# Addressing rows in bytes on SyncE, with one more column fetched and stored by it, in a graph layer kernel

## What was changed

Each partition's node numbers are multiplied by 128, the bytes of a row, on VectorE (`src_far`, `scat_far`), and SyncE's DMAs address `x` and `out` as flat arrays of bytes. SyncE fetches eight columns of source rows and stores five, and loads 32 numbers at a time, where it loaded 28 and 24. GpSimd has a column less of each. The bound that GpSimd's scatters check against is put into a register once. ScalarE issues the last node store before the edge group in which it was issued so far. Some small tiles share memory with `hte`.

```diff
-    SINGLE = 7
+    SINGLE = 8
     SINGLE0 = C - SINGLE
-    AT_ONCE = 4
-    STORED = 4
-    STORED_AT_ONCE = 6
+    AT_ONCE = 32
+    STORED = 5
+    STORED_AT_ONCE = 32
+    ROW_BYTES = 4 * F
+    POOL0 = STORED
...
+    x_bytes = x.rearrange("n f -> (n f)").bitcast(u8)
+    out_bytes = out.rearrange("n f -> (n f)").bitcast(u8)
...
+        w_all = [hte[0][:, a:b] for a, b in ((0, HF), (HF, 2 * HF), (2 * HF, 2 * HF + F))]
+        attn_all = hte[0][:, 2 * HF + F:3 * HF + F]
...
-                for i, v in enumerate(nodes):
-                    p, j = q * AT_ONCE + i // SINGLE, SINGLE0 + i % SINGLE
-                    sp.dma_start(ends[p:p + 1, 0, j, :], x[ds(v, 1), :]).then_inc(s_single, 16)
+                for e, v in enumerate(nodes, e0):
+                    p, j = e // SINGLE, SINGLE0 + e % SINGLE
+                    sp.dma_start(ends[p:p + 1, 0, j, :].bitcast(u8), x_bytes[ds(v, ROW_BYTES)]).then_inc(s_single, 16)
...
-                for i, v in enumerate(nodes):
-                    p, j = p0 + i // STORED, i % STORED
-                    sp.dma_start(out[ds(v, 1), :], base[p:p + 1, j, :], bounds_check="skip_entire_dma").then_inc(s_single_scat, 16)
+                for e, v in enumerate(nodes, e0):
+                    p, j = e // STORED, e % STORED
+                    sp.dma_start(out_bytes[ds(v, ROW_BYTES)], base[p:p + 1, j, :].bitcast(u8), bounds_check="skip_entire_dma"
+                                 ).then_inc(s_single_scat, 16)
...
+            largest = pool.to_reg(N - 1)
+
             def store_rows(idx, of):
                 nc.gpsimd.indirect_dma_start(out, bass.IndirectOffsetOnAxis(ap=idx, axis=0), of, None,
-                                             bounds_check=N - 1, oob_is_err=False).then_inc(s_scat, 16)
+                                             bounds_check=largest, oob_is_err=False).then_inc(s_scat, 16)
...
-                    for j in range(max(c0 + c, STORED), c0 + c + m):
+                    for j in range(max(c0 + c, POOL0), c0 + c + m):
...
-            act.wait_ge(s_sorted, 1)
-            act.wait_ge(s_src[1], 16 * IDX_DMAS[1])
-            act.dma_start(src_single.rearrange("(p c) w -> p (c w)", c=SINGLE), src_idx[:, SINGLE0:C]).then_inc(s_single_idx, 16)
+            act.wait_ge(s_far, 1)
+            act.dma_start(src_single.rearrange("(p c) w -> p (c w)", c=SINGLE), src_far[:]).then_inc(s_single_idx, 16)
...
                 t = third_with(g)
+                if m == M:
+
+                    node_store(m - 1)
                 act.wait_ge(s_ecent, g + 1)
...
-                if m - 1 < M:
+                if m < M:
                     node_store(m - 1)
-                if m < M:
                     node_square(m)
...
+            dve.wait_ge(s_src[1], 16 * IDX_DMAS[1])
+            V.tensor_scalar(src_far[:], src_idx[:, SINGLE0:C], float(ROW_BYTES), None, ALU.mult).then_inc(s_far, 1)
             dve.wait_ge(s_border, 16)
...
             step(V.tensor_scalar(scat_idx[:], moved, float(NOWHERE), None, ALU.add))
+            step(V.tensor_scalar(scat_far[:], moved[:, 0:POOL0], float(NOWHERE), float(ROW_BYTES), ALU.add, ALU.mult))
```

More of the change, by code:

```diff
@@ L104, in gnn_kernel @@
     assert M - MBEFORE <= NG - 2
+    u8 = mybir.dt.uint8
+    x_bytes = x.rearrange("n f -> (n f)").bitcast(u8)
+    out_bytes = out.rearrange("n f -> (n f)").bitcast(u8)
     x_n = x.rearrange("(p n) f -> p n f", p=PN)
@@ L133, in gnn_kernel @@
         w1_blocks = sb("w1_blocks", [P, G * F])
-        w_all = [sb(f"w_all{i}", [P, w.shape[1]]) for i, w in enumerate((W2s, W2d, W1))]
         ones = sb("ones", [P, P], bf16)
@@ L139, in gnn_kernel @@
         bias_parts = sb("bias_parts", [P, NB], bf16)
-        attn_all = sb("attn_all", [P, HF])
         eps = sb("eps", [P, 1])
@@ L162, in gnn_kernel @@
         single_idx = sb("single_idx", [1, EP * SINGLE], i32)
+        src_far = sb("src_far", [EP, SINGLE], i32)
+        scat_far = sb("scat_far", [EP, POOL0], i32)
         fix_f = sb("fix_f", [EP, 2])
@@ L316, in gnn_kernel @@
         s_single_idx = sem("s_single_idx")
+        s_far = sem("s_far")
         s_again = sem("s_again")
@@ L506, in _ @@
             sp.wait_ge(s_single_idx, 32)
-            for q in range(EP // AT_ONCE):
-                n = AT_ONCE * SINGLE
+            for e0 in range(0, EP * SINGLE, AT_ONCE):
+                e1 = min(e0 + AT_ONCE, EP * SINGLE)
                 _, nodes = nc.values_load_multi_w_load_instructions(
-                    single_idx[0:1, q * n:(q + 1) * n], engines=[mybir.EngineType.SP], min_val=0, max_val=N - 1,
+                    single_idx[0:1, e0:e1], engines=[mybir.EngineType.SP], min_val=0, max_val=(N - 1) * ROW_BYTES,
                     skip_runtime_bounds_check_because="src has nodes of x")
-                for i, v in enumerate(nodes):
-                    p, j = q * AT_ONCE + i // SINGLE, SINGLE0 + i % SINGLE
-                    sp.dma_start(ends[p:p + 1, 0, j, :], x[ds(v, 1), :]).then_inc(s_single, 16)
+                for e, v in enumerate(nodes, e0):
+                    p, j = e // SINGLE, SINGLE0 + e % SINGLE
+                    sp.dma_start(ends[p:p + 1, 0, j, :].bitcast(u8), x_bytes[ds(v, ROW_BYTES)]).then_inc(s_single, 16)
             sp.wait_ge(s_row, 1)
-            sp.dma_start(scat_single.rearrange("(p c) w -> p (c w)", c=STORED), scat_idx[:, 0:STORED]).then_inc(s_single_idx, 16)
+            sp.dma_start(scat_single.rearrange("(p c) w -> p (c w)", c=STORED), scat_far[:, 0:STORED]).then_inc(s_single_idx, 16)
             sp.wait_ge(s_single_idx, 48)
@@ L523, in _ @@
                 sp.wait_ge(s_store[b], 32 * len(range(b, M, XB)))
-            for p0 in range(0, EP, STORED_AT_ONCE):
-                e0, e1 = p0 * STORED, min(p0 + STORED_AT_ONCE, EP) * STORED
+            for e0 in range(0, EP * STORED, STORED_AT_ONCE):
+                e1 = min(e0 + STORED_AT_ONCE, EP * STORED)
                 _, nodes = nc.values_load_multi_w_load_instructions(
-                    single_idx[0:1, e0:e1], engines=[mybir.EngineType.SP], min_val=0, max_val=N - 1,
+                    single_idx[0:1, e0:e1], engines=[mybir.EngineType.SP], min_val=0, max_val=(N - 1) * ROW_BYTES,
                     skip_runtime_bounds_check_because="a DMA to NOWHERE is skipped")
-                for i, v in enumerate(nodes):
-                    p, j = p0 + i // STORED, i % STORED
-                    sp.dma_start(out[ds(v, 1), :], base[p:p + 1, j, :], bounds_check="skip_entire_dma").then_inc(s_single_scat, 16)
+                for e, v in enumerate(nodes, e0):
+                    p, j = e // STORED, e % STORED
+                    sp.dma_start(out_bytes[ds(v, ROW_BYTES)], base[p:p + 1, j, :].bitcast(u8), bounds_check="skip_entire_dma"
+                                 ).then_inc(s_single_scat, 16)
             sp.wait_ge(s_single_scat, 16 * EP * STORED)
@@ L620, in _ @@
                     pool.wait_ge(s_row, FIRST3[t] + i + 1)
-                    for j in range(max(c0 + c, STORED), c0 + c + m):
+                    for j in range(max(c0 + c, POOL0), c0 + c + m):
                         store_rows(scat_idx[:, j:j + 1], base[:, j, :])
-            pool.wait_ge(s_scat, 16 * (C - STORED + 2))
+            pool.wait_ge(s_scat, 16 * (C - POOL0 + 2))
         @block.scalar
@@ L629, in _ @@
             for dest, w in zip(w_all, (W2s, W2d, W1)):
-                act.dma_start(dest[:], bass.AP(tensor=w.tensor, offset=w.offset, ap=[[0, G], [w.shape[1], F], [1, w.shape[1]]])
+                act.dma_start(dest, bass.AP(tensor=w.tensor, offset=w.offset, ap=[[0, G], [w.shape[1], F], [1, w.shape[1]]])
                               ).then_inc(s_w, 16)
@@ L634, in _ @@
                 act.dma_start(dest, bass.AP(tensor=v.tensor, offset=v.offset, ap=[[0, EP], [0, G], [1, m]])).then_inc(s_w, 16)
-            act.dma_start(attn_all[:], attn.rearrange("a h f -> a (h f)").to_broadcast([P, HF])).then_inc(s_w, 16)
+            act.dma_start(attn_all, attn.rearrange("a h f -> a (h f)").to_broadcast([P, HF])).then_inc(s_w, 16)
             load_indices(act, 1, src_idx, src, s_src)
-            act.wait_ge(s_sorted, 1)
-            act.wait_ge(s_src[1], 16 * IDX_DMAS[1])
-            act.dma_start(src_single.rearrange("(p c) w -> p (c w)", c=SINGLE), src_idx[:, SINGLE0:C]).then_inc(s_single_idx, 16)
+            act.wait_ge(s_far, 1)
+            act.dma_start(src_single.rearrange("(p c) w -> p (c w)", c=SINGLE), src_far[:]).then_inc(s_single_idx, 16)
             act.wait_ge(s_single_idx, 16)
```

## The program it belongs to

```python
def _L0_gnn_ref(feat, r_feat, src, dst, W1, b1, W2s, b2s, W2d, b2d, attn):   # H, F = 2, 32
    n = feat.shape[0]                                          # 100000 nodes, 25000 edges
    feat_src = (feat @ W2s + b2s).reshape(n, H, F)
    feat_dst = (feat @ W2d + b2d).reshape(n, H, F)
    en = feat_src[src]
    ev = feat_dst[dst]
    e = jax.nn.leaky_relu(en + ev, negative_slope=0.2)
    e = jnp.sum(e * attn, axis=-1, keepdims=True)
    m = jax.ops.segment_max(e, dst, num_segments=n)
    m = jnp.where(jnp.isfinite(m), m, 0.0)
    ee = jnp.exp(e - m[dst])
    denom = jax.ops.segment_sum(ee, dst, num_segments=n)
    alpha = ee / jnp.maximum(denom[dst], 1e-09)
    msg = jax.nn.softmax(en * r_feat * alpha, axis=-1)
    g_sum = jnp.sum(jax.ops.segment_sum(msg, dst, num_segments=n), axis=1)
    return (feat + g_sum) @ W1 + b1

h = jnp.maximum(_layernorm(x, axis=-1), 0.0)
return x + _L0_gnn_ref(h, edge_attr, src, dst, W1, b1, W2s, b2s, W2d, b2d, attn)   # dst is sorted
```

## Where the time went without the edit

| what | value |
|---|---|
| time, median of 3 runs | 740.87 us (740.41 to 741.61) |
| the profiled execution's own time | 741.2 us |
| its span | 739.5 us |
| GpSimd busy | 555.9 us (75%) x585 |
| VectorE busy | 492.4 us (67%) x787 |
| TensorE busy (matmul) | 309.1 us (42%) x1873 |
| ScalarE busy | 182.7 us (25%) x278 |
| SyncE's row fetches | 896, 0.1 KB each |
| SyncE's row stores | 512, 0.1 KB each |
| granted TensorE clock, mean | 0.694 |

### Profiler output for the unedited kernel

One profiled execution on the slowest core, in us unless ns is written; L12 is line 12 of the kernel. 1 busy time (PEld: TensorE's weight loads), 2 busy tenths in 40 slices (PEclk: granted clock), 3 DMA queues, 4 the chain that ended last, 5 costly groups with the idle time before them and its releaser, 6 DMA issues.

```text
span 739.5 us, 10359 instructions
## 1 busy us (share of the span) xinstructions
PE 309.1 (42%) x1873; PEld 249.9 (34%) x1873; DVE 492.4 (67%) x787; ACT 182.7 (25%) x278; POOL 555.9 (75%) x585
## 2 busy tenths in 40 slices
PE   0054567563446474474727273664121121221440
PEld 0043356462345354363616162543010110111430
DVE  3854898858778773868387776764867767767300
ACT  0312323312134331424242424232121211211100
POOL 6777777777777777777777777777777777677777
PEclk9995697795768876586859696976555555555555
DMA  1897432432141413232321312110000000000000
GB/s 32 260 263 104 127 77 63 126 71 69 14 117 22 125 14 70 69 70 70 70 70 17 95 13 70 14 40 9 8 9 11 12 14 12 12 12 13 13 13 11
DMA packets 28681, 42.52 MB, mean 58 GB/s; under 512 B 15733, under 2 KB 25105, under 8 KB 25357
## 3 DMA queue, kind: packets, MB, share of 16 engines
q10 hardware_dynamic: 6118, 23.08, 10.7%
q0 software_dynamic: 18528, 8.92, 8.1%
q1 hardware_dynamic: 3968, 9.85, 5.4%
HBM read 26.40 MB, written 16.05 MB: 57 GB/s over the span
## 4 chain that ended last, share of the span: by engine, by line
SPq 48%; issue 22%; POOL 15%; DVE 6%; DMA 4%; PE 2%; ACT 2%; ACTq 1%; POOLq 0%; DVEq 0%
SPq L514 39%; POOL out_dram L609 15%; SPq L509 9%; DMA src_idx<-in_src_dram 2%; PE ps_b L854 1%; DMA src_single<-src_idx 1%; DMA single_idx<-src_single 1%; DVE esum L1257 1%; DVE ends L1252 1%; DVE ends L1280 1%; DVE er L1242 1%; PE ps_te L847 1%; ACT ends L725 0%; DVE ps_few L1240 0%; ACTq L442 0%
## 5 line engine op out<-in xcount | busy, mean ns | idle before, releaser
L609 POOL DMA_INDIRECT out_dram<-ends,scat_idx x192 | 187.1, 975 | 61.2 <-issue 60.6
L545 POOL DMA_INDIRECT ends<-in_x_dram,dst_idx x196 | 186.0, 949 | 59.8 <-issue 59.8
L545 POOL DMA_INDIRECT ends<-in_x_dram,src_idx x189 | 180.1, 953 | 59.6 <-issue 57.4
L822 PE MATMUL ps_te<-ident,xce 128*128 128x128 f32 x98 | 27.4, 434 | 158.7 <-DVE xce L1127 141.6
L801 PE MATMUL ps_om<-w_blocks,htm 128*125 128x128 f32 x400 | 76.0, 317 | 0.0
L822 PEld LDWEIGHTS ps_te<-ident,xce 128*128 128x128 f32 x98 | 17.4, 216 | 165.9 <-DVE xce L1127 144.1
L1092 DVE TENSOR_TENSOR xm<-ps_om,xm 125x512 f32<-125x512 f32 x50 | 33.4, 686 | 51.2 <-PE ps_om L801 51.1
L801 PEld LDWEIGHTS ps_om<-w_blocks,htm 128*125 128x125 f32 x400 | 64.8, 205 | 0.0
L847 PE MATMUL ps_te<-ident,ends 128*128 128x128 f32 x49 | 15.7, 394 | 117.2 <-ACT ends L725 112.3
L788 PE MATMUL ps_tm<-ident,xcm 125*128 125x125 f32 x200 | 35.1, 304 | 46.1 <-DVE xcm L1084 35.2
L847 PEld LDWEIGHTS ps_te<-ident,ends 128*128 128x128 f32 x49 | 7.4, 190 | 121.8 <-ACT ends L725 115.4
(11 more groups left out here) (201 smaller groups left out, 824.3 us busy)
## 6 DMA issues: line engine op xcount, KB each, us to landing
ends<-in_x_dram SPq DMA_DIRECT2D x896, 0.1 KB
out_dram<-xm ACTq DMA_DIRECT2D x12, 896.0 KB
out_dram<-ends SPq DMA_DIRECT2D x512, 0.1 KB
xm<-in_x_dram ACTq DMA_DIRECT2D x9, 896.0 KB
er<-in_edge_attr_2x_dram SPq DMA_DIRECT2D x1, 3696.0 KB
ends<-in_x_dram,dst_idx POOLq DMA_INDIRECT x196, 2.5
out_dram<-ends,scat_idx POOLq DMA_INDIRECT x192, 2.1
ends<-in_x_dram,src_idx POOLq DMA_INDIRECT x189, 2.4
```

The costliest lines, as they stand in the source:

```text
L545: nc.gpsimd.indirect_dma_start(ends[:, side, j, :], None, x, bass.IndirectOffsetOnAxis(ap=idx[:, j:j + 1], axis=0)).then_inc(done, 16)
L609: nc.gpsimd.indirect_dma_start(out, bass.IndirectOffsetOnAxis(ap=idx, axis=0), of, None, bounds_check=N - 1, oob_is_err=False).then_inc(s_ ...
L822: t = nc.tensor.transpose(ps_te[:, o * EP:(o + 1) * EP], flat(xce[:, side, c + a * G:c + (a + 1) * G, :]), ident[0:EP, 0:EP])
```

## A guess before measuring

The prediction took GpSimd to bound the kernel. From 740.87 us it subtracted 2.56 us for one gather and one scatter, counting nothing for the moves and the earlier node store, giving 738.3 us, with a range of 732.7 to 739.3 us.

## On the chip

The kernel needs nearly the same time, 0.39% less.

| | before | after |
|---|---|---|
| median | 740.88 us (740.41 to 741.99, 5 runs) | 738.25 us (736.91 to 738.29, 5 runs) |
| ratio to before | | 0.9961, 95% interval 0.9949 to 0.9973 |
| span of the profiled execution | 739.5 us | 735.3 us |
| GpSimd busy | 555.9 us x585 | 552.3 us x583 |
| SyncE's last row fetch issued | 500.4 us | 478.8 us |

The kernel is 2.63 us faster, by the medians; the interval allows a gain of 2.0 to 3.8 us. The profiled execution is the fastest of the five, 1.2 us or more ahead of the other four, so its span shows more than the medians do.

What follows compares the result with a forecast made beforehand.

Steps and rivals of the forecast that it cites:

- GpSimd sets the end: Whole kernel: GpSimd works from first gather to last scatter, which starts at 737.0 of 739.5 us.
- nothing but about 0.3 us: Between two GpSimd DMAs: only about 0.3 us of issue, from its first gather to its last scatter.
- The sum of one gather and one scatter, 1.27 + 1.29 us: GpSimd's DMAs: the change takes one of each away, 2.56 us, so 740.87 falls to 738.3 us.
- SyncE would have room for 256 rows more: SyncE's fetches and stores: rows get some 0.08 us cheaper, fetches end near 476 us, stores near 695 us, before GpSimd.
- The strongest way to the other side: SyncE's rows: register operation stays, fetches last until 567 us, SyncE ends last at about 832 us; chance of slower 0.14.
- The moves for the scatters' bound, counted as nothing: GpSimd's sequencer: 194 moves of 29 ns go, counted as nothing because the sequencer runs ahead, the last by 15.6 us.
- The earlier node store, counted as nothing: Before GpSimd's first scatter, 1.3 us earlier: the store only keeps its landing ahead of GpSimd; counted as nothing.
- the 29 ns a scatter that the range kept open at its lower end: GpSimd's scatters: if moves do hold each by 29 ns, the time falls 5.6 us more, to 732.7 us.

## Afterwards

### Why the prediction was right

The main cause: GpSimd works through its indirect DMAs one after the other, with a pause of about 0.30 us between two, and the change takes two of them from it. A gather and a scatter cost 2.56 us, by the durations in the trace of the kernel before, and the medians moved by 2.63 us, from 740.88 to 738.25 us. With the two columns given back to GpSimd, and byte addresses, larger loads, the one bound register and the earlier store all kept, the kernel took 740.67 us beside 740.75 us for the kernel before (ratio 1.0001, interval 0.9992 to 1.001): all other parts together bring nothing by themselves, to within about 0.7 us.

- **That GpSimd sets the end** was right. The page's chain of waits puts 48% of the time before on SyncE, but with the two columns given back SyncE ended 74 us earlier than before and the time stayed where it was. The chain had crossed from GpSimd over to SyncE's work by way of one addition on VectorE that ended 0.04 us before a scatter, inside that scatter's usual pause of 0.30 us; the rows that the scatter stores had been ready for some 29 us. The forecast's "nothing but about 0.3 us" between two DMAs overlooked one pause of 3 us among the scatters; both kernels have it, so the difference of their times does not hold it.
- **The sum of one gather and one scatter, 1.27 + 1.29 us**, was right: 738.3 us was said and 738.25 us measured. That they agree to 0.1 us is partly luck, since the interval allows a gain of 2.0 to 3.8 us. Neither column was moved alone, so the shares of the two rest on their durations in the trace.
- **That SyncE would have room for 256 rows more**, since byte addresses would take a register operation of 37 ns with the gap behind it from every row, some 0.08 us, and larger loads perhaps 0.01 us, was right. A fetched row went from 0.519 to 0.433 us, a stored one from 0.405 to 0.313 us; beside the kernel with node numbers and the same loads, byte addresses took 0.079 and 0.089 us, and the larger loads are left with 0.007 us of the fetch at most. The forecast had 0.43 and 0.32 us, and the fetches' end at 476 us, which came at 478.8 us. The stores began and ended a few microseconds earlier than said: at 486.6 and 686.9 us, where 490 and 695 us were forecast.
- **The strongest way to the other side**, that rows keep their price and SyncE ends last at 832 us, is what happens without the byte addresses: with the eight and five columns kept but rows addressed by node number, the kernel took 828.33 us. So the addresses save no time themselves; they are what lets SyncE carry the columns. The 832 us were a little high: without byte addresses a fetched row cost 0.512 us, where 0.519 us was priced. The larger loads may be why; no run changed them alone.
- **The moves for the scatters' bound, counted as nothing**, since the sequencer runs ahead, was right, reason and number. The forecast took it from one row, which shows the last move 15.6 us ahead of the last scatter. The trace of the kernel before bears it out for the others: 146 of 194 moves run twelve DMAs ahead of their own, some 15.6 us, and none less than 1.49 us ahead. Many of them fall into the pause between two earlier scatters, and the pause stays 0.30 us without them: with the bound given to every scatter again the kernel took 737.71 us, no more than with one register, and the pauses were 60.9 us in all in both. So the 29 ns a scatter that the range kept open at its lower end were not to be had.
- **The earlier node store, counted as nothing**: right within what the times can show. With the store back in its place the kernel took 737.94 us, and in its trace the first scatter waited 0.22 us longer, though the store had landed 0.3 us before the last gather ended.

The Trainium skill, DMA: Bandwidth & Descriptors, section Issuing engines are not separate DMA queues, says that starting DMAs on several engines only saves the time that a sequencer takes to start them, which it calls usually small beside the DMA. The first half agrees with this case in so far as the change moved only the starting of DMAs, though the trace counts 0.95 to 0.97 us of each as GpSimd's own work and not as its sequencer's. The second half does not hold for this kernel: about 1.27 us of GpSimd for a DMA stand beside a median of 2.1 to 2.5 us from issue to landing on the page of the kernel before, and 577 of them, one after the other, take 733.8 of the 739.5 us.

### What to carry to other kernels

Look for the engine that never waits, and price the change by what it takes from that engine; a chain of waits that names another engine has to be checked at the place where it crosses over, by whether the event that released the work is the one that the work needed. A part that brings nothing alone may still be what makes the rest possible: SyncE gave 0.08 to 0.09 us a row, and without that the kernel with the same two columns was 88 us slower than before. Moving work to a slow but idle engine is bounded by its own end: here 128 rows cost SyncE 128 x 0.433 = 55 us to fetch and 128 x 0.313 = 40 us to store, to spare GpSimd 1.27 and 1.29 us, and of the 46 us that SyncE still has in hand at the end another stored column would take nearly all (this was not tried).

### What the runs showed of the hardware that was not expected

- GpSimd's sequencer runs up to twelve indirect DMAs ahead of GpSimd, about 15.6 us: 146 of the 194 register moves in the kernel before are that far ahead of their own DMA. So a move of 29 ns per scatter costs nothing, and a pause of 0.30 us in which one runs is no longer for it: 60.9 us of pauses with 193 such moves and 60.9 us with none.
- Once among the scatters the pause is 3 us instead of 0.30 us, in the kernels before and after and with the moves back. In the kernel before, the sequencer made no move from 616.6 to 634.6 us; GpSimd ran twelve scatters in that time, stood still from 631.9 us on, and went on at 634.8 us. So the pause is the end of a halt of the sequencer of 18 us. What halts it stays open; no run was made for it.
- A register operation that the trace shows as 37 ns was worth 0.079 us of a fetched row and 0.089 us of a stored one when it went away with equal loads, more than twice its own duration, since a gap behind it went too.
